# Behind a state-space scan: the state-free part of the output moved into the scan, one product after it, key terms in buffers of their own

## The diff under test

The parts of the output that do not depend on the scanned states (mod, u @ Cmat, the residual) are formed, added to X and transposed to `XT` in eight pieces at steps 12, 16, ... 40 of the scan. Behind the scan, one product Cmat, G gives the transposed rest, which VectorE adds to `XT` (`xT`), for batch 0 and then batch 1; the untransposed rest (`ssm`) comes later, ahead of `zadd`. The key terms of units 6 and 7 get buffers of their own in the space of weights no longer used, ScalarE writes their first part, and they are loaded part by part, unit 6 on ScalarE's queue. Values of unit 6, unit 7's projections and the context norm of unit 10 are ordered behind unit 6's first scores or first shift. Warm-up matmuls ahead of the scan go from 8 to 14, ten follow its first product, each step with a piece has two dummy matmuls in place of one, and two one-column activations are placed at the table changes.

```diff
@@ -103,7 +103,14 @@
...
 RING = 3
-WARM_UP = (8, 3, 2, 1)
+WARM_UP = (14, 3, 2, 1)
+FIRST_BURST = 10
+
+
+IN_SCAN = [("pre", 0), ("preT", 0), ("pre", 1), ("preT", 1)]
+PIECES = {"pre": 2, "preT": 2}
+PIECE_AT = {12 + 4 * n: x for n, x in enumerate((item, i) for item in IN_SCAN for i in range(PIECES[item[0]]))}
+assert max(PIECE_AT) < T - 8
...
@@ -307,9 +314,15 @@
...
     line([("scan",)], ("uproj", 4), ("uproj", 5), ("finish", last_group(5)), ("mod2",), ("vproj", 9), ("kload", 9))
+    line([("cnorm", 10)], ("shift", GROUP_AT[(6, 0)]))
     for b in range(B):
-        line([("ssm", b), ("xT", b), ("qproj", 2 * SA2 + b), ("qsplit", 2 * SA2 + b), ("qload", 2 * SA2 + b)], ("scan",))
-    line([("cnorm", 10)], ("scan",))
+        line([("xT", b), ("qproj", 2 * SA2 + b), ("qsplit", 2 * SA2 + b), ("qload", 2 * SA2 + b)], ("scan",))
+        line([("ssm", b)], ("xT", b), ("shift", GROUP_AT[(6, 0)]))
+        line([("zadd", 2 * SA2 + b)], ("ssm", b))
+    line([("kproj", 6)], ("xT", 1))
+    line([("vproj", 6)], ("scores", GROUP_AT[(6, 0)], 3))
+    for kind in ("qproj", "kproj", "vproj"):
+        line([(kind, 7)], ("shift", GROUP_AT[(6, 0)]))
     return n
...
@@ -403,6 +416,12 @@
...
         out.append(item)
+        if kind == "scan":
+            for x in IN_SCAN:
+                out.append(x)
+                done[x] = t
+                if x[0] in IN_RING:
+                    uses += 1
     return out
@@ -526,6 +545,9 @@
...
+
+        kp_self = [w_sb[:, at:at + PARTS * T // 2].bitcast(BF16).rearrange("p (n t) -> p n t", n=PARTS) for at in (W_COLS["q1"][0], W_COLS["w3"][0])]
+        spare = sb("spare", [128, 1])
...
@@ -642,13 +664,16 @@
...
+        def key_parts(u):
+            return kp_self[UNITS[u][1]] if UNITS[u][0] == SA2 else kp[KSPLITS.index(u) % 2]
+
...
-            if i >= 2:
+            if i >= 2 and UNITS[KSPLITS[i]][0] != SA2:
                 e.wait_ge(k_landed[KSPLITS[i - 2]], landings(KSPLITS[i - 2]))
...
@@ -895,6 +929,22 @@
...
+            def piece(key, i):
+
+                kind, last = key[0], None
+                dst = claim(pe, key) if i == 0 else ring[BANK[key][0]]
+                if kind == "pre":
+                    b = key[1]
+                    taken(pe, ("mod2",))
+                    to = dst[:, i * 128:(i + 1) * 128]
+                    nc.tensor.matmul(to, ones_row[:, :], modrow[:, b, :], start=True, stop=False)
+                    last = nc.tensor.matmul(to, UT[:, i * 128:(i + 1) * 128, b], W("cmat", S_STATE), start=False, stop=True)
+                elif kind == "preT":
+                    taken(pe, ("pre", key[1]))
+                    last = nc.tensor.transpose(dst[:, i * 128:(i + 1) * 128], X[key[1]][:, i, :], id_sb[:, :])
+                if i == PIECES[kind] - 1:
+                    last.then_inc(full(key), 1)
+
@@ -902,15 +952,20 @@
...
                                  start=True, stop=False, skip_group_check=True).then_inc(scan_pre, 1)
+                keep_clock(FIRST_BURST)
                 for t in range(2, T):
...
                                      stop=(t == T - 1), skip_group_check=True).then_inc(scan_h, 1)
-                    keep_clock(1)
+                    if t in PIECE_AT:
+                        piece(*PIECE_AT[t])
+                    keep_clock(2 if t in PIECE_AT else 1)
...
                 kind = item[0]
+                if item in IN_SCAN:
+                    continue
                 if kind == "scores":
@@ -946,8 +1001,12 @@
...
                 elif kind == "xT":
-                    taken(pe, ("ssm", item[1]))
-                    turn(item, X[item[1]])
+                    b = item[1]
+                    if b == 0:
+                        pe.wait_ge(first_state, 1)
+                        pe.wait_ge(scan_g, T - 1)
+                    dst = claim(pe, item)
+                    nc.tensor.matmul(dst[:, 0:T], W("cmat", S_STATE), G[:, :, b], start=True, stop=True).then_inc(full(item), 1)
                 elif kind == "cT":
@@ -1023,12 +1082,9 @@
...
                     b = item[1]
-                    pe.wait_ge(states_done, 1)
                     dst = claim(pe, item)
                     for qt in range(QT):
-                        to = dst[:, qt * 128:(qt + 1) * 128]
-                        nc.tensor.matmul(to, ones_row[:, :], modrow[:, b, :], start=True, stop=False)
-                        last = nc.tensor.matmul(to, G[:, qt * 128:(qt + 1) * 128, b], W("cmat", S_STATE), start=False, stop=True)
+                        last = nc.tensor.matmul(dst[:, qt * 128:(qt + 1) * 128], G[:, qt * 128:(qt + 1) * 128, b], W("cmat", S_STATE), start=True, stop=True)
                     last.then_inc(full(item), 1)
...
@@ -1090,9 +1148,6 @@
...
                     nc.scalar.activation(XT[b][:, :], src[:, 0:T], ACT.Identity, scale=C(g), bias=C(bias) if bias else 0.0).then_inc(free(item), 1)
-                elif kind == "xT":
-                    src = filled(act, item)
-                    nc.scalar.activation(XT[item[1]][:, :], src[:, 0:T], ACT.Copy).then_inc(free(item), 1)
                 elif kind == "cT":
@@ -1106,9 +1161,9 @@
...
                         act.wait_ge(keys_split, i)
-                    if layer == SA0:
-                        nc.scalar.activation(kp[i % 2][:, 0, 0:n], src[:, 0:n], ACT.Identity, bias=C("bk0")).then_inc(k_parts[UNITS[u][1]], 1)
-                    elif layer != SA2:
+                    if layer in (SA0, SA2):
+                        nc.scalar.activation(key_parts(u)[:, 0, 0:n], src[:, 0:n], ACT.Identity, bias=C(f"bk{layer}")).then_inc(k_parts[UNITS[u][1]], 1)
+                    else:
@@ -1121,6 +1176,17 @@
...
                     act.dma_start(tri_sb[:, :], tri).then_inc(in_rest, 16)
+                elif item == ("kload", 6):
+
+                    act.wait_ge(late_cleared, 2)
+                    for part in range(PARTS):
+                        if part < 2:
+                            act.wait_ge(k_parts[0], 2 + part + 1)
+                        else:
+                            act.wait_ge(keys_split, KSPLITS.index(6) + 1)
+                        for n in range(TERMS):
+                            if K_TERM[n] == part:
+                                act.dma_start(k_term(6, n).rearrange("p (h t) -> p h t", t=T), key_parts(6)[:, part, :]).then_inc(k_landed[6], 16)
                 elif item == ("kload", 0):
@@ -1166,6 +1232,8 @@
...
                     nc.scalar.activation(hT[:, 0, :], src[:, 0:T], ACT.Relu, bias=C("b_f1")).then_inc(free(item), 1)
+                elif item == ("warm", 0):
+                    nc.scalar.activation(spare[:, :], col_sb[:, 0:1], ACT.Silu)
                 elif kind == "win":
@@ -1178,6 +1246,7 @@
...
                         nc.scalar.activation(G[:, t, :], scan_ps[:, (t - 1) * B:t * B], ACT.Silu).then_inc(scan_g, 1)
+                    nc.scalar.activation(spare[:, :], col_sb[:, 0:1], ACT.Exp)
                 elif kind == "mod1":
@@ -1270,9 +1339,11 @@
...
                     residual(u)
+                    if UNITS[u][0] == SA2:
+                        taken(dve, ("ssm", b))
                     dve.wait_ge(z_landed[u], 16)
                     nc.vector.tensor_tensor(r[b][:, :, :], z[b][:, :, :], X[b][:, :, :], ALU.add).then_inc(chain_s[b], 1)
-                elif kind == "ssm":
+                elif kind in ("pre", "ssm"):
                     b = item[1]
@@ -1356,22 +1427,25 @@
...
                     nc.vector.tensor_tensor(qp[b][:, 2, :], qr[b][:, :], qp[b][:, 1, :], ALU.subtract).then_inc(q_parts[b], 1)
+                elif kind == "preT":
+                    src = filled(dve, item)
+                    nc.vector.tensor_copy(XT[item[1]][:, :], src[:, 0:T]).then_inc(free(item), 1)
+                elif kind == "xT":
+                    src = filled(dve, item)
+                    taken(dve, ("preT", item[1]))
+                    nc.vector.tensor_tensor(XT[item[1]][:, :], src[:, 0:T], XT[item[1]][:, :], ALU.add).then_inc(free(item), 1)
                 elif kind == "ksplit" and UNITS[item[1]][0] in (SA0, SA2):
...
                     n, i = KEYS[UNITS[u][0]], KSPLITS.index(u)
-                    p = kp[i % 2]
+                    p = key_parts(u)
                     taken(dve, ("kproj", u))
-                    if UNITS[u][0] == SA2:
-                        keys_free(dve, i)
-                        own(nc.vector.tensor_copy(p[:, 0, 0:n], kf[:, 0:n]))
-                        after_own()
                     own(nc.vector.tensor_tensor(kf[:, 0:n], kf[:, 0:n], p[:, 0, 0:n], ALU.subtract))
                     after_own()
-                    if UNITS[u][0] == SA0:
+                    if UNITS[u][0] in (SA0, SA2):
                         b = UNITS[u][1]
                         nc.vector.tensor_tensor(p[:, 1, 0:n], kf[:, 0:n], kf[:, 0:n], ALU.max).then_inc(k_parts[b], 1)
-                        dve.wait_ge(k_parts[b], 2)
+                        dve.wait_ge(k_parts[b], 2 if UNITS[u][0] == SA0 else 4)
                     else:
```

(29 more changed lines are left out.)

## The program it belongs to

```
u[t]  = (xn[t] @ W_in.T + b_in) @ Bmat               # 64 wide, t = 0..255
g[0]  = 0
g[t]  = silu((g[t-1] + u[t-1]) @ A.T)                  # the silu part of the state, step by step
s[t]  = g[t] + u[t]                                   # the state
mod   = mean(program_probs) @ W_prog.T + b_prog
X     = X + s @ Cmat + mod                            # (256, 128) per batch
q, k, v = X @ Wq, X @ Wk, X @ Wv                       # the next layer, self attention
```

## Where the time went without the edit

| what | before |
| --- | --- |
| timed runs, us | 640.94, 717.32, 723.17 |
| median, us | 717.32 |
| profiled execution, us | 636.7 |
| its span, us | 634.9 |
| TensorE matmul busy | 536.4 us (84%) |
| VectorE busy | 308.9 us (49%) |
| ScalarE busy | 261.4 us (41%) |
| GpSimd busy | 123.8 us (20%) |
| mean granted clock of TensorE | 0.912 |

### Its profile

How to read it: one execution, slowest core, us unless ns; L and a number is a source line. 1 busy time by engine, 2 the same in 40 slices (tenths; PEclk the granted TensorE clock), 3 DMA queues, 4 the chain that set the end, 5 groups by cost and what they waited for, 6 DMA issues and landing times.

```text
span 634.9 us, 10174 instructions
## 1 busy us (share of the span) xinstructions
PE 536.4 (84%) x3792; PEld 275.0 (43%) x3808; DVE 308.9 (49%) x810; ACT 261.4 (41%) x578; POOL 123.8 (20%) x123
## 2 busy tenths in 40 slices
PE   4898988999788778999999999679778998488894
PEld 3556543347354234555555556235413334043332
DVE  4763578875475721000000003646467874586772
ACT  1255535564534253333333332345414566056353
POOL 9317220010110109600000000236601002010000
PEclk9999989999979798999999996679857999689798
DMA  5712241000110200000000001301130010200000
GB/s 153 287 34 54 68 110 28 2 2 2 26 50 23 55 1 1 1 1 0 2 1 1 0 1 38 100 19 11 30 73 22 5 19 1 43 1 23 5 11 9
DMA packets 41562, 20.80 MB, mean 33 GB/s; under 512 B 19480, under 2 KB 40601, under 8 KB 41370
## 3 DMA queue, kind: packets, MB, share of 16 engines
q1 hardware_dynamic: 38640, 15.46, 10.1%
q10 hardware_dynamic: 2872, 4.68, 2.0%
HBM read 6.54 MB, written 0.79 MB: 12 GB/s over the span
## 4 chain that ended last, share of the span: by engine, by line
PE 57%; DVE 20%; DMA 7%; issue 6%; ACT 5%; SPq 4%; POOL 1%; DVEq 0%; ACTq 0%; POOLq 0%
PE st_ps L896 12%; DVE rowmax L1234 12%; PE st_ps L908 8%; PE st_ps L851 7%; PE o_ps L888 6%; PE ring L824 6%; DMA q_pack<-shift_t 3%; ACT probs_e L1071 2%; PE ring L801 2%; PE ring L967 2%; SPq L720 2%; DMA q_pack<-qp 2%; PE ring L978 2%; PE ring L927 1%; PE ring L807 1%
## 5 line engine op out<-in xcount | busy, mean ns | idle before, releaser
L1234 DVE TENSOR_REDUCE rowmax<-ring 128x1 f32<-128x512 f32 (+1 forms) x288 | 184.0, 684 | 47.4 <-PE ring L824 33.8
L1071 ACT ACTIVATE probs_e<-st_ps 128x1024 f32<-128x1024 f32 x144 | 145.1, 1024 | 105.0 <-PE st_ps L851 92.9
L896 PE MATMUL st_ps<-dist_sb,idb_sb 128*128 128x512 bf16 x252 | 97.7, 394 | 0.1
L824 PE MATMUL ring<-k_odd,q_pack 96*128 96x256 bf16 (+1 forms) x224 | 70.4, 376 | 23.2 <-DMA q_pack<-qp 7.5
L1180 ACT ACTIVATE w_sb<-st_ps 64x2 f32<-64x2 f32 x255 | 42.1, 165 | 92.1 <-PE st_ps L908 92.1
L908 PEld LDWEIGHTS st_ps<-w_sb 64*64 64x64 f32 x508 | 47.7, 131 | 59.2 <-ACT w_sb L1180 59.2
L908 PE MATMUL st_ps<-w_sb 64*64 64x2 f32 x508 | 69.4, 205 | 4.2 <-ACT w_sb L1180 4.2
L1453 POOL TENSOR_TENSOR rs<-ve,half 128x2 f32<-128x2 f32 x20 | 14.4, 721 | 269.2 <-DVE ve L1305 200.7
L1414 DVE TENSOR_TENSOR w_sb<-w_sb 64x512 f32<-64x512 f32 x1 | 0.7, 683 | 135.4 <-ACT w_sb L1180 135.4
L851 PE MATMUL st_ps<-q_pack,k_odd 128*128 128x256 bf16 x320 | 56.1, 288 | 8.3 <-DMA q_pack<-shift_t 5.8
L824 PE MATMUL ring<-k_even,q_pack 96*128 96x512 bf16 x128 | 50.1, 431 | 5.3 <-DMA q_pack<-qp 2.4
(11 more groups left out here) (183 smaller groups left out, 613.9 us busy)
## 6 DMA issues: line engine op xcount, KB each, us to landing
q_pack<-qp SPq DMA_DIRECT2D x72, 64.0 KB, 2.0
k_even<-kp SPq DMA_DIRECT2D x24, 128.0 KB
k_odd<-kp SPq DMA_DIRECT2D x24, 128.0 KB, 2.4
w_sb<-in_w ACTq DMA_DIRECT2D x1, 2048.0 KB
k_odd<-kp SPq DMA_DIRECT2D x18, 64.0 KB
tok_sb<-in_toks ACTq DMA_DIRECT2D x1, 832.0 KB, 7.7
q_pack<-shift_t SPq DMA_DIRECT2D x44, 4.0 KB
ctxT_sb<-in_ctx_t SPq DMA_DIRECT2D x1, 512.0 KB, 6.1
```

The lines of the kernel that those rows point to most:

```text
L824: last = nc.tensor.matmul(to, q_rows(u, 0, rows_n)[:, h * T + qt * 128:h * T + (qt + 1) * 128], k_rows(u, 0, rows_n)[:, h * n_keys:(h + 1) ...
L896: nc.tensor.matmul(st_ps[1][:, 0:512], idb_sb[:, :], dist_sb[:, :, :].rearrange("p t k -> p (t k)"), start=True, stop=True)
L1071: nc.scalar.activation(probs_e[n % 3][:, :], st_ps[n % 2][:, :], ACT.Exp, scale=exp_scale(STEPS[n][0])).then_inc(exp_done, 1)
L1234: nc.vector.tensor_reduce(rowmax[gi % 2][:, qt, j0:j0 + n], src[:, :].rearrange("p (h k) -> p h k", h=n), AX_X, ALU.max)\
```

## Expected

The prediction took one chain, the scan and then the way to the next layer's first scores, to set the end. Its terms, +7 - 4.7 - 5.5 - 4 = -7 us against 636.7, gave 630 us, range 619 to 644.

## Timing with the edit

New time over old: 1.1412, so slower.

The changed kernel takes 729.18 us, the median of four runs (725.84 to 736.25), where the kernel before takes 679.13 (four runs, 638.45 to 723.17). The ratio is 1.1412 with a 95% interval of 1.1358 to 1.1467. The kernel before has two levels of its own, near 639 us and, in 3 of its 18 runs in this study, near 720; the ratios and all that follows compare with the runs near 639, of which the profile before (636.7 us) is one.

The account below looks back on a forecast made before the run.

Parts of the forecast that it names:

- The scan as a term of 7 us: In the scan: added pieces and transposes 5.4 us, first burst about 1.7, together 7 us, all on the chain.
- The bursts should keep most runs out of that: At the scan: dummy-matmul bursts keep most runs from a scan at 1.2 GHz, 0.3 us a step slower; median 717.32 falls.
- The strongest way to the other side: Through the scan: warm-up idle or uneven steps leave the clock low, about 708 us or 720; slower by over 2% 0.07.
- The way to the first scores, -10.2 us: From the scan's last step to the next layer's first scores: savings of 4.7 us and about 5.5 us.
- 4.7 for work taken out ahead of the first projection: Last step's end to key product: only one product and one add remain, about 1.3 us, so 4.7 us go.
- 5.5 behind it: Key product to first scores: later value products, two queues and key parts sent as they come save about 5.5 us.
- Moving unit 7 and the context keys behind the scores, -4 us: At the second shift, waiting on the key loads' queue: moving this work behind frees perhaps 4 us.

## Looking back

### Why the prediction was wrong

**The outcome.** The forecast was a gain of 7 us, to 630 us; the kernel came out 14% slower, at 729.18 us against 639. The main cause is that the eight pieces (bias, product, transposes, in float32) placed into the scan's steps made TensorE's granted clock fall from 1.00 to 0.50, after which a scan with one dummy matmul a step could not bring it back. With the same matmuls moved behind the scan, the clock stayed at 1.00 and the kernel took 651.01 us: 78 of the 90 us lost are the pieces' place.

**The scan as a term of 7 us: wrong, and the step that failed.** The sum charged the pieces with their own length, about 5.4 us, and the first burst with 1.7, all at the full clock. The lengths were about right: the first step with a piece took 1.58 us, 1.05 more than one without, and the burst cost 1.8. What it put at nothing is what the pieces do to the clock of all the steps behind them. The other 212 us of the scan, from the fall to the end, ran at 0.84 us an ordinary step in place of 0.53, and the steps as a whole took 85.2 us more than before: by an estimate from these steps, some 75 us for about 241 steps at 0.31, and some 10 for the pieces themselves, most of which ran at the lower clock too. That this price comes from the pieces and not from time or chance was shown by moving them: with the first piece at step 120 in place of 12 the clock held until 2.6 us behind it and the time was 695.48 us (two runs), 33.7 less, where 108 steps at 0.31 make 33.5.

**"The bursts should keep most runs out of that": wrong.** The forecast read from the trace that the clock had come back only just ahead of the scan, and took the danger to lie there. With the bursts the scan did start at 1.00, and in the trace the clock was lost 1.6 us behind the start of the first piece; all four runs took 725.84 to 736.25 us, at mean granted clocks of 0.762 to 0.775. Without the bursts, pieces kept, the kernel took 732.24 us (726.42 to 734.99), and its scan started at 1.00 as well. So bursts ahead did not guard the steps with the pieces; whether they help against a low clock at the scan's start no run here decides. What helped was a burst behind the pieces: 24 dummy matmuls after the last one brought the clock back in about 3 us and the kernel to 668.84 us, still 18 us more than with the pieces out of the scan.

**The strongest way to the other side: named, underrated.** The forecast told of uneven steps that leave the scan at the lower clock, 708 to 720 us (its own 630 and 254 steps of 0.3 us make 706, not 708), and gave slower a chance of 0.07. The mechanism was nearly this one, but unevenness alone isn't enough: with the pieces behind the scan and six dense bf16 matmuls in each of those eight steps, 1.60 us long where a piece's step was 1.58, the clock stayed at 1.00 (661.24 us). The trace of the kernel before held a warning that the forecast didn't use. Behind its scan stand the very matmuls of the four pieces of bias and product, in float32, from 380.92 on, without dummies and after 0.72 us of waiting. Its windows:

```profile
381.00:382.00 1.00, 1.00 (x6) 0.76 (x6) 0.00 (x0) 0.00 (x0) 0.00 (x0) 1.00 0.00 0
382.00:383.00 1.00, 1.00 (x6) 0.65 (x5) 0.29 (x1) 0.00 (x0) 0.00 (x0) 1.00 0.00 0
383.00:384.00 1.00, 1.00 (x5) 0.80 (x4) 0.13 (x1) 0.00 (x0) 0.00 (x0) 0.66 0.00 0
```

TensorE is busy for all of the three microseconds (the number behind the comma), and the granted clock (the third number from the end) falls 2.4 us after these matmuls began. The chance was not argued from this.

**The way to the first scores, -10.2 us: right in kind, too large.** In the changed kernel 12.9 us lie between the last silu and the first scores, against 19.2, so 6.4 of the 10.2 came, at granted clock 0.50 where that way had a mean of 0.73 before. Of the 4.7 for work taken out ahead of the first projection 3.7 came (6.0 us became 2.3), of the 5.5 behind it 2.6 (13.2 became 10.6). Nearly all of the gain belongs to the order. With the pieces behind the scan it is 12.8 us from the one product to the first scores, and 18.8 once values, second product and context norm are let in ahead of them again. The one product, the key buffers and the second queue, all still there, then leave 0.4 us against the 19.2 before. That is at granted clock 0.50, and what they give at the clock of before isn't shown.

**Moving unit 7 and the context keys behind the scores, -4 us: wrong in sign.** The forecast took the work of unit 7 (the second batch of the self attention) and of unit 10 (the context keys of the last layer) out of the way of a shift, a small transfer that a step of the exponentials waits for, and counted 4 us as gained. This is the other half of that order. From first scores to the end it takes 247.2 us against 235.6, and 247.4 with the pieces behind the scan, where the clock held. The deferred projections and values do not vanish; they stand on TensorE between the first scores and the first step of the exponentials, a stretch that grew from 9.0 to 16.3 us, at granted clock 0.50. With the order released and the pieces behind the scan, the way to the first scores became 5.7 us longer in the trace and the rest 11.9 us shorter (235.5); the times, 649.27 against 651.01 us, overlap. The stall of a shift behind the key loads of unit 10 was not removed but moved, from 407 us to 440 with the pieces behind the scan, 9.8 us either way. So in neither order did the change pay with the clock held in the scan. By these stretches the changed kernel's additions are 1.8 for the burst, about 6 for the pieces (an estimate, four at 1.05 and four at 0.4) and 11.8, against 6.4 back, some 13 us more than before, where 11.7 were measured with the pieces behind the scan.

**A busy engine and the clock.** The Trainium skill, "TensorE: Matmul & The Clock Gate", in its part on the HAM clock gate, says that the throttled state is the default and that activity releases it; this case's traces agree, with 0.50 and 1.00 as the levels and a dense stretch as the release. The same page's section on HAM oscillation in real kernels puts the danger in gaps without matmuls. Here TensorE showed no gap as the clock fell: by the profile, in which the ends of matmuls are modelled, it was busy 1.00 of 1.00 us in the microsecond before the fall and in that of the fall, with small float32 matmuls in between the dense ones. The measurement decides, and a busy engine is no safeguard.

**Still open.** Which matmuls of a piece do it, and whether their type, their size or the dummies missing beside them counts, wasn't tried; in the traces the clock fell after one or two pieces of bias and product and before any transpose. Of the kernel before at 717 to 723 us no trace was taken. Its run of 719.32 us had a mean granted clock of 0.764, where six near 639 had 0.903 to 0.911, and the 80 us between them are 0.31 us on each of 254 steps. That fits a scan at the lower clock, but it is argued and not shown. 4.5 of the 11.8 us behind the first scores lie behind the first step and were not located.

### What to carry to other kernels

In a latency-bound loop that lives on dummy matmuls, a slot on TensorE is not free because the engine idles there: price useful work in it by what it does to the granted clock for the rest of the loop, and measure it behind the loop too, which was the best place here (651.01 us). If it must go in, put a dense stretch of matmuls behind it (668.84 us against 729.18); whether dense matmuls beside it in the same steps would keep the clock up wasn't tried. Work ordered behind a milestone is paid behind it; look at what waits there, and at which clock it will run, before counting it as gone. When a profile shows a near miss of the clock, ask what the change does to each later stretch, not only to the one that nearly missed.

### What the runs showed of the hardware that was not expected

- The clock fell while TensorE was busy without a break by the profile: in four traces 1.6, 2.6, 3.6 and 5.4 us after the first piece's start.
- Holding and raising are different. One 128x512 bf16 matmul in every 0.53 us step held 1.00 for 134 us; the same one in every 0.84 us step did not raise it from 0.50 in 204 us. 24 of them end to end raised it after about 3 us.
- At half clock a step of the scan costs 0.84 us, 1.6 times and not twice the 0.53, since ScalarE's 165 ns stay as they are; the rest of the step grows from 0.365 to 0.675 us, 1.85 times.
- Behind the scan, among small float32 matmuls and waits for loads, the clock fell in all five kernels that came out of the scan at 1.00 (the kernel before, the three with the pieces behind the scan, the one with the dense stretch): with the pieces moved there and nothing else changed, to a mean of 0.56 from 382.0 to the first scores at 402.4, and 0.50 from there to 420.
